# Turning the probabilities of half a step by transfers on the sync queue, in an attention and feed-forward kernel on one core

## The chip, the cores and the metric

The kernel runs on one core of a Trainium2 chip. The metric is the device time of one execution in microseconds (us).

## The reference

Sixteen batches of 256 tokens, 512 wide, go through one block: attention with 16 heads of 32, whose queries come from the normalised tokens and whose keys and values come from a context tensor, and then a gated feed-forward part with a hidden width of 2048.

```
x = x + attention(layernorm(x), ctx, ctx)      # causal, per head: softmax(q k^T * 32**-0.5) v
h = layernorm(x)
x = x + (silu(h Wgate^T) * (h Wup^T)) Wdown^T
```

## The kernel before

**Steps and ticks.** The work is cut into steps. A step does the attention of one set of 32 heads (two batches of 16; a head is 256 queries by 256 keys) and, at the same time, the feed-forward part of the tokens whose attention the step ahead has finished. FIRST has one batch of heads and no feed-forward part. SECOND, with which this case deals, has 32 heads and the feed-forward part of two token tiles of 128. Seven MIDDLE steps (32 heads, four token tiles) follow, then the last ones. A step is walked in ticks t; each tick has three parts. Head t of a step is scored in tick t, so SECOND's two halves are its ticks 0 to 15 and 16 to 31. The heads are counted through the kernel as n = 32 i + t - 16, where i is the step (SECOND is i = 1). Between the attention's instructions TensorE (PE) works through a written list of feed-forward products, 15 in a tick of SECOND. The list of one hidden tile of 128 is 12 gate products, 12 up products and, at every second tile, 12 down products; two hidden tiles take four ticks. In what follows, four ticks that begin with a t divisible by 4 are called a group.

**Every engine has its own list in order.** What an engine does in a tick stands in its function `at` (on SP, the sync engine that issues most transfers, in `attention` and `feed_forward`), and it runs strictly in that order; semaphores tie the engines together. Where SP waits, all that it has yet to issue waits too.

**The probabilities.** In tick t, PE scores head t (L801), VectorE (DVE) masks and takes the maximum (L1040), ScalarE (ACT) takes the exponentials (L1191) into `probs`. For the product with the values the probabilities must be turned (keys on partitions) and split into two float16 parts, a high and a low one. There are two ways:

- On PE (FIRST and SECOND, `on_pe`): one tick later PE turns three 128x128 blocks of `probs` into the PSUM bank `pt_ps` (L812), ACT rounds them into the high part (L1233) and DVE takes the low part from PSUM and that (L1060), both into `pt`.
- By transfer (the steps behind): in tick t ACT rounds the unturned `probs` into `p_parts` (L1240), DVE takes the low part (L1064), both in SBUF, and SP issues one transposing transfer (`turn_probs`, L642 to L647) in its tick t + 1; it lands in `pt_later`, in the memory named `raw`.

In either case PE multiplies head t with the values in tick t + 3, part 1, in SECOND (L831, `LAG_V`). `pt` has three buffers, `p_parts` has three.

**What else SECOND has on its queues.** SECOND splits the feed-forward weights once for all: GpSimd (POOL) subtracts rounded from raw weights into `gu_lo` (L1367) and `dn_lo` (L1377), and PE waits for these (L901, L874). SP loads the raw weights ahead (L575, L578) and stores the low parts to memory for the later steps (L583, L587), 512 KB each; every such store waits for POOL. Before each group SP also copies the split queries and keys into `stacks`, three transfers for each of three heads (`fill_from`, L508; ACT issues the fourth three). In one group SP's list holds nine such fills, a set of four weight transfers (L587, L578, L583, L575) after tick 4m + 1, and a pair (L583, L575) after tick 4m + 3; at t = 24 it also loads the next batch (L541, L542).

Of the kernel before, what the change touches and what calls it, by code (L numbers as in the profile page):

```python
# [37 lines left out]
HEADS, HD = 16, 32  # L38
# [7 lines left out]
H_PAIR = 2 * HEADS  # L46
FILLS = H_PAIR // 4
LAG_T, LAG_V = 1, 3
PT, PT_LATER = 3, 4
# [13 lines left out]
FIRST = Step(range(HEADS, H_PAIR), 2, (2, 3), ())  # L63
SECOND = Step(range(H_PAIR), 2, (0, 1, 2, 3), (2, 3))
# [75 lines left out]
def build(nc, x, ctx, gu_w, dn_w, out):  # L140
# [33 lines left out]
    with ExitStack() as stack:  # L174
# [102 lines left out]
        def heads(i, t):  # L277

            return H_PAIR * i + t - HEADS

        first_dma = 2 * H_PAIR - HEADS
        assert first_dma % PT_LATER == 0
# [4 lines left out]
        def pt_of(n):  # L287

            return pt[:, n % PT] if n < first_dma else pt_later[:, n % PT_LATER]

# [10 lines left out]
        def on_pe(step):  # L301

            return step in (FIRST, SECOND)

        def turns(n):
# [225 lines left out]
        def _(sp):  # L531
# [110 lines left out]
            def turn_probs(i, t):  # L642
                n = heads(i, t)
                sp.wait_ge(p_lo_done, n + 1)
                sp.wait_ge(pv_done, n - PT_LATER + 1)
                sp.dma_start_transpose(pt_of(n), p_parts[:, n % PT].rearrange("p a n -> p (a n)")
                                       ).then_inc(pt_loaded[n % PT_LATER], 16)  # L647

            def attention(i, t, step):
                if t == 3 and step not in (FIRST, LAST):  # L650
                    load_x(i, step)
                if t - 1 in step.heads and not on_pe(step):
                    turn_probs(i, t - 1)
# [92 lines left out]
        def _(pe):  # L746
# [164 lines left out]
            def at(i, t, part, step):  # L911
# [5 lines left out]
                if part == 0 and fill_at(t, step) is not None and not in_pairs(step):  # L917
                    turn_qk(i, fill_at(t, step))
                if part == 1 and on_pe(step) and t - LAG_T in step.heads:
                    turn_probs(i, t - LAG_T)  # L920
# [45 lines left out]
        def _(dve):  # L966
# [154 lines left out]
            def at(i, t, part, step):  # L1121
                if part == 0 and t in step.heads:
                    mask_scores(i, t, step)
                if part == (2 if in_pairs(step) else 1) and fill_at(t, step) is not None:
                    split_qk_lo(i, fill_at(t, step))
                if part == 2 and t - (LAG_T if on_pe(step) else 0) in step.heads:
                    split_probs_lo(i, t - (LAG_T if on_pe(step) else 0))
                for j in gates_ended(t, part, step):
# [57 lines left out]
        def _(act):  # L1186
# [87 lines left out]
            def at(i, t, part, step):  # L1274
                if part == 0 and fill_at(t, step) is not None and not in_pairs(step):
                    split_qk_hi(i, fill_at(t, step))
                if part == 1 and on_pe(step) and t - LAG_T in step.heads:
                    split_probs_hi(i, t - LAG_T)
                if part == 1 and t in step.heads:
                    exponentials(i, t)  # L1280
                    if not on_pe(step):
                        split_probs_hi(i, t)
# [197 lines left out]
```

## Time and profile before

| | us |
|---|---|
| median of 3 runs (1328.35 to 1332.13) | 1328.88 |
| the profiled execution, its own time | 1328.99 |
| its span, first to last instruction | 1327.2 |
| SECOND, second half, ticks 16 to 31 (about 109.6 to 163) | 53.4 |

The granted clock of TensorE is 0.995 over the span, and 1.00 in the whole of SECOND. Times below are counted from the span's start. SECOND ends near 182: MIDDLE's first product starts at 182.65.

### The profile page before, as it was taken

What the parts mean: (1) busy time and instruction counts of PE and PEld (TensorE: products, weight loads), DVE (VectorE), ACT (ScalarE), POOL (GpSimd) and SP (SyncE); (2) the same over time, 40 slices, a digit from 0 to 9 for tenths busy, and PEclk for the clock granted to TensorE, in tenths of its full rate; (3) what the DMA queues carried; (4) which work ended last, traced back from release to release, by engine and by line L of the source; (5) the groups of instructions that cost most, each with busy time, mean ns of one, the idle gap of its engine ahead of it and who ended that gap; (6) DMA issues with size and microseconds to landing.
All of it is one profiled execution on the core that took longest, in us unless ns stands there. A gap on an engine that the chain in (4) does not pass through costs nothing.

```text
span 1327.2 us, 23546 instructions
## 1 busy us (share of the span) xinstructions
PE 1289.8 (97%) x7719; PEld 1069.7 (81%) x7724; DVE 871.0 (66%) x2462; ACT 579.8 (44%) x1223; POOL 421.5 (32%) x459
## 2 busy tenths in 40 slices
PE   6789989999999999999999999999999999999998
PEld 4488878888888888888888888888888888888898
DVE  5787767676676766777677766767567775753312
ACT  5555534552555425444345525554255543521111
POOL 5668822322233312223123221333122231211111
PEclk8999999999999999999999999999999999999999
DMA  8598979885797958988598857979498785932353
GB/s 328 165 331 275 302 220 232 181 201 148 197 222 166 208 149 231 200 187 188 162 220 187 206 149 200 217 163 212 145 229 206 184 193 153 191 109 99 134 193 130
DMA packets 270744, 259.28 MB, mean 195 GB/s; under 512 B 183072, under 2 KB 213280, under 8 KB 270624
## 3 DMA queue, kind: packets, MB, share of 16 engines
q1 hardware_dynamic: 247744, 236.13, 67.2%
q10 hardware_dynamic: 22880, 21.65, 7.0%
q8 instruction: 63, 1.03, 0.3%
q14 instruction: 57, 0.47, 0.1%
HBM read 149.42 MB, written 20.97 MB: 128 GB/s over the span
## 4 chain that ended last, share of the span: by engine, by line
PE 88%; POOL 4%; DMA 2%; issue 2%; DVE 2%; SPq 1%; ACT 1%; DVEq 0%; POOLq 0%; ACTq 0%
PE gate_ps L905 26%; PE up_ps L905 25%; PE down_ps L883 25%; PE pv_ps L831 4%; PE score_ps L801 4%; PE turn_ps L769 2%; POOL gu_lo L1367 2%; DMA x_in<-x_dram 1%; POOL dn_lo L1377 1%; DMA stacks<-split 1%; SPq L508 1%; DVE x_pairs L1118 1%; DMA raw<-dn_dram 0%; PE up_ps L883 0%; DMA x_pairs<-gu_dram 0%
## 5 line engine op out<-in xcount | busy, mean ns | idle before, releaser
L1358 POOL TENSOR_TENSOR h_lo<-h_full,h_hi 128x512 fp32r<-128x512 f32 (+1 forms) x128 | 156.8, 1225 | 534.2 <-ACT h_hi L1268 534.2
L1191 ACT ACTIVATE probs<-probs,neg_max 128x128 f32<-128x128 f32 (+1 forms) x512 | 209.7, 450 | 213.1 <-DVE neg_max L1040 208.5
L1268 ACT ACTIVATE h_hi<-h_full 128x512 fp32r<-128x512 f32 (+1 forms) x144 | 84.2, 585 | 343.0 <-DVE h_full L1102 341.8
L905 PE MATMUL gate_ps<-yt_hi,gu_hi 128*128 128x512 f32 (+1 forms) x576 | 213.0, 370 | 6.6 <-POOL gu_lo L1367 4.0
L905 PE MATMUL gate_ps<-yt_hi,gu_lo 128*128 128x512 f32 (+1 forms) x576 | 216.0, 375 | 0.0
L905 PE MATMUL up_ps<-yt_hi,gu_lo 128*128 128x512 f32 (+1 forms) x576 | 214.8, 373 | 0.0
L905 PE MATMUL gate_ps<-yt_lo,gu_hi 128*128 128x512 f32 (+1 forms) x576 | 211.9, 368 | 0.0
L905 PE MATMUL up_ps<-yt_hi,gu_hi 128*128 128x512 f32 (+1 forms) x576 | 211.9, 368 | 0.0
L905 PE MATMUL up_ps<-yt_lo,gu_hi 128*128 128x512 f32 (+1 forms) x576 | 211.8, 368 | 0.0
L883 PE MATMUL down_ps<-dn_hi,h_hi 128*128 128x512 f32 x498 | 197.2, 396 | 3.2 <-ACT h_hi L1268 2.5
L883 PE MATMUL down_ps<-dn_hi,h_lo 128*128 128x512 f32 x498 | 198.1, 399 | 0.0
L883 PE MATMUL down_ps<-dn_lo,h_hi 128*128 128x512 f32 x498 | 195.5, 393 | 0.0
L1118 DVE TENSOR_TENSOR x_pairs<-x_pairs,down_ps 128x512 f32<-128x512 f32 x221 | 150.2, 683 | 53.7 <-PE down_ps L883 52.3
L1040 DVE CUSTOM_DVE_ANT_0 probs<-score_ps,mask 128x128 f32<-128x128 f32 x472 | 149.3, 353 | 54.0 <-PE score_ps L801 52.0
L1064 DVE SCALAR_TENSOR_TENSOR p_parts<-probs,p_parts 128x384 f16<-128x384 f32 x208 | 129.5, 622 | 73.6 <-ACT p_parts L1240 72.4
L1094 DVE SCALAR_TENSOR_TENSOR h_full<-h_full,gate_ps 128x512 f32<-128x512 f32 (+1 forms) x144 | 90.2, 626 | 74.8 <-ACT h_full L1264 74.7
L1077 DVE TENSOR_REDUCE heads_out<-pv_ps 128x132 f32<-128x396 f32 (+1 forms) x152 | 76.6, 504 | 78.8 <-PE pv_ps L831 59.0
L1102 DVE SCALAR_TENSOR_TENSOR h_full<-h_full,up_ps 128x512 f32<-128x512 f32 (+1 forms) x144 | 89.6, 622 | 58.7 <-PE up_ps L905 58.2
L905 PEld LDWEIGHTS gate_ps<-yt_hi,gu_hi 128*128 128x128 f32 x576 | 109.0, 189 | 22.7 <-DVE h_full L1094 4.9
L905 PEld LDWEIGHTS gate_ps<-yt_hi,gu_lo 128*128 128x128 f32 x576 | 108.7, 189 | 16.5
L905 PEld LDWEIGHTS up_ps<-yt_hi,gu_lo 128*128 128x128 f32 x576 | 108.6, 188 | 16.5
L905 PEld LDWEIGHTS up_ps<-yt_lo,gu_hi 128*128 128x128 f32 x576 | 108.7, 189 | 16.3
(119 smaller groups left out, 1976.1 us busy)
## 6 DMA issues: line engine op xcount, KB each, us to landing
gu_lo<-gu_lo_dram SPq DMA_DIRECT2D x128, 512.0 KB, 4.6
dn_lo<-dn_lo_dram SPq DMA_DIRECT2D x64, 512.0 KB, 4.0
stacks<-split SPq DMA_DIRECT2D x342, 64.0 KB, 2.5
stacks<-split ACTq DMA_DIRECT2D x318, 64.0 KB, 3.2
gu_lo_dram<-gu_lo SPq DMA_DIRECT2D x16, 512.0 KB, 6.7
out_dram<-x_pairs SPq DMA_DIRECT2D x32, 256.0 KB, 4.5
x_in<-x_dram SPq DMA_DIRECT2D x15, 512.0 KB, 4.3
ctx_in<-ctx_dram SPq DMA_DIRECT2D x15, 512.0 KB, 5.2
```

Source lines behind the costliest of these rows:

```text
L801: mm = pe.matmul(score_ps[:, tile * 2 * P:(tile + 1) * 2 * P], s[:, 0, tile * P:(tile + 1) * P], s[:, 1, :], start=True, stop=True)
L883: mm = pe.matmul(down_bank(a, b, step)[:], (h_lo if term == 1 else h_hi)[:, hh, b * P:(b + 1) * P], dn_lo[:, dn_lo_buffer(i, a), hh] if te ...
L905: mm = pe.matmul((gate_ps, up_ps)[u][:, columns(step)], gu_lo[:, gu_lo_buffer(i, a), u, k] if term == 2 else gu_hi[:, a, u, k], (yt_lo if ...
L1040: dve.tensor_tensor_reduce(probs[:, t % 2, lo:hi], scored[:, tile * 2 * P:tile * 2 * P + hi - lo], mask[:, m:], -SCALE, -NEG, ALU.add, ALU ...
L1064: dve.scalar_tensor_tensor(out=p_parts[:, heads(i, t) % PT, 1, :], in0=probs[:, t % 2], scalar=P_SCALE, in1=p_parts[:, heads(i, t) % PT, 0 ...
L1077: dve.tensor_reduce(heads_out[:, n % 2, :, hs[0] % 4:hs[0] % 4 + k, :].rearrange("p q h v -> p h q v"), pv_ps[:, 0:6 * VP * k].rearrange(" ...
L1094: dve.scalar_tensor_tensor(out=hf, in0=hf, scalar=1.0, in1=gate_ps[:, columns(step)], op0=ALU.add, op1=ALU.mult).then_inc(gate_free, 1)
L1102: dve.scalar_tensor_tensor(out=hf, in0=hf, scalar=0.5, in1=up_ps[:, columns(step)], op0=ALU.mult, op1=ALU.mult).then_inc(up_free, 1)
L1118: dve.tensor_tensor(x, x, down_bank(k, tile, step)[:], ALU.add).then_inc(down_free, 1)
L1191: act.activation(p, p, ACT.Exp, bias=neg_max[:, t % 2, tile:tile + 1], scale=-1.0).then_inc(exp_done, 1)
L1268: act.activation(h_hi[:, j % per, columns(step)], h_full[:, j % 2, columns(step)], ACT.Copy).then_inc(h_hi_done, 1)
L1358: pool.tensor_tensor(h_lo[:, j % per, columns(step)], h_full[:, j % 2, columns(step)], h_hi[:, j % per, columns(step)].bitcast(F32), ALU.s ...
```

## The change

The heads of SECOND's second half (n = 32 to 47) are split and turned the way of the later steps: PE's three transposes of each go, ACT's and DVE's splits read `probs` in SBUF and move from tick t + 1 to tick t, and SP issues 16 transposing transfers. They land in the old `pt` buffers (three), since `raw` still holds weights; SP therefore waits for the values product three heads back, in place of four. The values product stays in tick t + 3 and waits for the landing (`pt_loaded`).

```diff
-        first_dma = 2 * H_PAIR - HEADS
+        first_dma, first_later = heads(1, HEADS), 2 * H_PAIR - HEADS
...
-            return pt[:, n % PT] if n < first_dma else pt_later[:, n % PT_LATER]
+            return pt[:, n % PT] if n < first_later else pt_later[:, n % PT_LATER]
...
+        def turned_on_pe(t, step):
+
+            return step is FIRST or (step is SECOND and t < HEADS)
...
-                sp.wait_ge(pv_done, n - PT_LATER + 1)
+                sp.wait_ge(pv_done, n - (PT if n < first_later else PT_LATER) + 1)
...
-                if t - 1 in step.heads and not on_pe(step):
+                if t - 1 in step.heads and not turned_on_pe(t - 1, step):
                     turn_probs(i, t - 1)
...
-                if part == 1 and on_pe(step) and t - LAG_T in step.heads:
+                if part == 1 and t - LAG_T in step.heads and turned_on_pe(t - LAG_T, step):
                     turn_probs(i, t - LAG_T)
...
-                if part == 2 and t - (LAG_T if on_pe(step) else 0) in step.heads:
-                    split_probs_lo(i, t - (LAG_T if on_pe(step) else 0))
+                if part == 2 and t - LAG_T in step.heads and turned_on_pe(t - LAG_T, step):
+                    split_probs_lo(i, t - LAG_T)
+                if part == 2 and t in step.heads and not turned_on_pe(t, step):
+                    split_probs_lo(i, t)
...
-                    if not on_pe(step):
+                    if not turned_on_pe(t, step):
                         split_probs_hi(i, t)
```

The added lines move the numbers of those behind them by four on SP and PE: L508 becomes L512, L646 becomes L650, L831 becomes L835.

SP's list before, from the set of four weight transfers after tick 21 to the first fills of tick 25 (`dn_lo_dram`, `gu_lo_dram` are the stores, `raw` and `x_pairs` the weights' buffers, `x_in` and `ctx_in` the next batch):

```order
L587 DMA dn_lo_dram<-dn_lo 128x1024 [waits dn_lo_done]
L578 DMA raw<-dn_dram 128x1024
L583 DMA gu_lo_dram<-gu_lo 128x1024 [waits gu_lo_done]
L575 DMA raw<-gu_dram 128x1024
L541 DMA x_in<-x_dram 128x2x512 [waits turned,v_ready]
L542 DMA ctx_in<-ctx_dram 128x2x512
L583 DMA gu_lo_dram<-gu_lo 128x1024 [waits gu_lo_done]
L575 DMA x_pairs<-gu_dram 128x1024
L508 DMA stacks<-gu_lo 32x2x256 [waits turn_lo_done,scores_done]
```

The same stretch of SP's list with the change, one row further:

```order
L591 DMA dn_lo_dram<-dn_lo 128x1024 [waits dn_lo_done]
L582 DMA raw<-dn_dram 128x1024
L587 DMA gu_lo_dram<-gu_lo 128x1024 [waits gu_lo_done]
L579 DMA raw<-gu_dram 128x1024
L650 DMA_TRANSPOSE pt<-p_parts 128x6x128 [waits pv_done,p_lo_done] x2
L545 DMA x_in<-x_dram 128x2x512 [waits turned,v_ready]
L546 DMA ctx_in<-ctx_dram 128x2x512
L587 DMA gu_lo_dram<-gu_lo 128x1024 [waits gu_lo_done]
L579 DMA x_pairs<-gu_dram 128x1024
L650 DMA_TRANSPOSE pt<-p_parts 128x6x128 [waits pv_done,p_lo_done]
L512 DMA stacks<-gu_lo 32x2x256 [waits turn_lo_done,scores_done]
```

Heads 22 and 23 are turned behind the set of four, head 24 behind the pair and ahead of the fills.

PE's list before in tick 25, around the values product of head 22:

```order
L883 MATMUL down_ps<-dn_lo,h_hi 128x512
L812 MATMUL pt_ps<-ident,probs 128x128 [waits p_lo_done,exp_done]
L812 MATMUL pt_ps<-ident,probs 128x128 x2
L831 MATMUL pv_ps<-v_parts,pt 128x99 [waits pv_reduced,p_lo_done]
L831 MATMUL pv_ps<-v_parts,pt 128x99 x5
L883 MATMUL down_ps<-dn_hi,h_lo 128x512 [waits h_lo_done]
```

The same place in tick 25 with the change:

```order
L887 MATMUL down_ps<-dn_lo,h_hi 128x512
L835 MATMUL pv_ps<-v_parts,pt 128x99 [waits pv_reduced,pt_loaded1]
L835 MATMUL pv_ps<-v_parts,pt 128x99 x5
L887 MATMUL down_ps<-dn_hi,h_lo 128x512 [waits h_lo_done]
```

The transposes of head 24 are gone, and the values product waits for a landing in place of DVE's split.

## Rows read from the trace of the kernel before

**Rows 1.** the page's first lines: span, then busy time of each engine

```profile
span 1327.2 us, 23546 instructions
...
PE 1289.8 (97%) x7719; PEld 1069.7 (81%) x7724; DVE 871.0 (66%) x2462; ACT 579.8 (44%) x1223; POOL 421.5 (32%) x459
```

**Rows 2.** stretches of SECOND's second half: us, busy per engine, PEclk, DMA share, GB/s

```profile
109.60:163.00 53.40, 49.88 (x417) 46.32 (x415) 42.48 (x146) 27.33 (x68) 44.28 (x61) 1.00 0.89 294
...
123.00:136.40 13.40, 12.79 (x111) 12.00 (x110) 10.86 (x39) 7.10 (x18) 12.19 (x18) 1.00 0.91 294
136.40:149.80 13.40, 11.97 (x102) 10.98 (x101) 9.77 (x36) 5.37 (x13) 10.43 (x15) 1.00 0.98 325
```

**Rows 3.** waits, 110 to 172: who, for whom, us in total, times, longest

```profile
POOL dn_lo L1377 <- PE down_ps L883: 7.7, 4, 2.6
...
PE gate_ps L905 <- POOL gu_lo L1367: 1.6, 3, 0.6
```

**Rows 4.** timeline of PE: start, us, line, operation; in brackets the idle time ahead

```profile
128.64 0.44 PE L831 MATMUL pv_ps<-v_parts,pt 128*128 128x99 bf16 x6
...
131.02 0.49 PE L812 MATMUL pt_ps<-ident,probs 128*128 128x128 f32 x3
131.34 0.43 PE L831 MATMUL pv_ps<-v_parts,pt 128*128 128x99 bf16 x6
...
134.23 0.36 PE L905 MATMUL gate_ps<-yt_hi,gu_hi 128*128 128x256 f32 x1 [0.61 <-POOL gu_lo L1367]
...
142.04 0.43 PE L831 MATMUL pv_ps<-v_parts,pt 128*128 128x99 bf16 x6
...
157.35 0.44 PE L831 MATMUL pv_ps<-v_parts,pt 128*128 128x99 bf16 x6
...
170.12 0.44 PE L831 MATMUL pv_ps<-v_parts,pt 128*128 128x99 bf16 x6
```

**Rows 5.** timeline of SP's queue: start and us of issuing

```profile
112.81 0.33 SPq L583 DMA_DIRECT2D gu_lo_dram<-gu_lo  x1
113.18 0.43 SPq L575 DMA_DIRECT2D x_pairs<-gu_dram  x1
113.73 5.85 SPq L508 DMA_DIRECT2D stacks<-gu_lo  x9
119.62 0.71 SPq L587 DMA_DIRECT2D dn_lo_dram<-dn_lo  x1
...
121.92 0.50 SPq L575 DMA_DIRECT2D raw<-gu_dram  x1
126.18 0.33 SPq L583 DMA_DIRECT2D gu_lo_dram<-gu_lo  x1
```

**Rows 6.** the transposing transfers of all later steps: issuing ns min/median/max, landing

```profile
L646 SPq DMA_TRANSPOSE raw<-p_parts x208: 1210/1246/2702, 186.4 to 1175.7; - x104
...
DMA to landing us min/median/max: 2.7/3.8/8.4
```

**Rows 7.** timeline of SP's queue in a MIDDLE step

```profile
304.60 1.25 SPq L646 DMA_TRANSPOSE raw<-p_parts  x1
305.90 1.89 SPq L508 DMA_DIRECT2D stacks<-split  x3
```

**Rows 8.** transfers issued 119 to 123, KB each, us to landing

```profile
raw<-gu_dram SPq DMA_DIRECT2D x1, 512.0 KB, 8.5
```

**Rows 9.** fills issued 140.2 to 146.6, and those of the whole span

```profile
stacks<-gu_lo SPq DMA_DIRECT2D x9, 64.0 KB, 7.2
...
stacks<-split SPq DMA_DIRECT2D x342, 64.0 KB, 2.5
```

**Rows 10.** a stretch that holds one transposing transfer alone; columns as in group 2

```profile
579.50:580.90 1.40, 1.40 (x8) 1.14 (x7) 0.50 (x4) 1.37 (x4) 0.71 (x1) 1.00 0.71 141
```

**Rows 11.** DVE's low split, on PSUM and on SBUF: ns min/median/max

```profile
L1060 DVE SCALAR_TENSOR_TENSOR pt<-pt_ps,pt x48: 509/547/558, 17.5 to 168.5; 128x384 f16<-128x384 f32 x48
...
L1064 DVE SCALAR_TENSOR_TENSOR p_parts<-probs,p_parts x208: 548/558/1522, 185.8 to 1175.1; 128x384 f16<-128x384 f32 x104
```

**Rows 12.** the fullest stretch of the DMA engines, columns as in group 2

```profile
142.00:152.00 10.00, 7.94 (x73) 7.33 (x72) 8.02 (x26) 4.93 (x13) 9.58 (x14) 1.00 1.05 360
```

More of the change, by code:

```diff
@@ L1276, in at @@
                     split_qk_hi(i, fill_at(t, step))
-                if part == 1 and on_pe(step) and t - LAG_T in step.heads:
+                if part == 1 and t - LAG_T in step.heads and turned_on_pe(t - LAG_T, step):
                     split_probs_hi(i, t - LAG_T)
```

## The prediction, written before the changed kernel was run

> **What bounds the kernel now.** I read three views of SECOND's second half. The busy times by stretch come first: in the 53.4 us from tick 16 to tick 31 PE is busy for 49.9 us, POOL for 44.3 and DVE for 42.5, and the 16 DMA engines show a share of 0.89 [rows 1]. That is 13.35 us for each group of four ticks. Then the waits: PE loses only 1.6 us to POOL's low weights, and POOL 7.7 us to PE's down products [rows 2]. So PE sets the pace and POOL stands close behind it: one instruction that finds PE ready 0.61 us early is shown in [rows 3]. Last, SP's queue, which no busy time counts. A group of before takes it 6.3 us for nine fills (the eight sets of SECOND run from 5.79 to 6.89; one of 5.85 is shown), 2.80 us for the set of four weight transfers (119.62 to 122.42) and 0.80 for the pair (112.81 to 113.61) [rows 4]. That is 9.9 us of 13.35, and behind the set SP sits from 122.42 to 126.18 until POOL's next weights are there [rows 4]. SP has 3.4 us to spare in a group, and this is what the change spends.
>
> **What the change removes.** PE's three transposes of a head hold it from 131.02 to 131.34 [rows 3], so 0.32 us; 16 heads give 5.1 us. If nothing else moved, POOL would stop PE from taking all of it. POOL is busy 11.1 us of a group on average, and it may not run ahead of PE's products, so a group could shrink from 13.35 to some 12.5 at best. ACT and DVE do the same two splits as before, a tick earlier and from SBUF: DVE's median goes from 547 to 558 ns [rows 10]. ACT's (490 to 524 ns by its groups, no row) is as small, and ACT is busy only 27 of 53 us [rows 1]. I cost both at nothing. What hides them is that DVE has 11 us of slack in the stretch [rows 1]; with that gone they would cost some 0.05 us a head, under 1 us in all.
>
> DVE's split has a tail, though: 558 ns in the middle but 1522 at most [rows 10], and where it starts 0.23 us behind a POOL instruction of 1.14 us it takes 1.33 us [rows 11]. The version on PSUM never took over 558 ns, with POOL busy for five sixths of the time. So beside POOL a split costs up to 0.8 us more on DVE, and may hold POOL back by its own 0.56 us. The Trainium skill says the same in its page "SBUF — State Buffer" (the shared port between VectorE and GpSimd): an operation of VectorE with both inputs in SBUF and a GpSimd operation that reads SBUF exclude each other for a whole instruction, and the later one waits. By that rule all 16 splits would lock against POOL; it speaks against the change, and the trace agrees. In numbers from the rows: 16 x 0.56 = 9.0 us more on POOL's 44.3 is 53.3 of 53.4 us, a POOL without slack. In DVE's time it is at most 16 x 0.8 = 13 us, on 42.5. This alone takes away PE's gain; a group would stay near 13.4.
>
> **What it adds on SP's queue.** A transposing transfer takes SP 1246 ns to issue in the middle, never under 1210, and 1.30 us from its start to the next start behind it [rows 5, 6]. Four in a group are 5.2 us. 9.9 + 5.2 = 15.1 us of issuing in a group of 13.35: the queue no longer fits, and SP becomes what sets the pace. I walk it through from SP's free moment at 113.6 [rows 4]; head 16's two splits, some 0.55 us each, let it start at about 114.2 (an estimate). Order and durations: transfer 1.3, three fills 2.1, transfer 1.3, six fills 4.2, set of four 2.8, transfer, transfer, pair 0.8, and again. Head 18 is then issued at 114.2 + 1.3 + 2.1 + 1.3 + 4.2 + 2.8 = 125.9. Head 22 comes 15.1 later, at 141.0; head 26 at 157.05, since tick 24 has the next batch's two loads between (0.95 us by SP's timeline); head 30 at 171.65, the last set lacking one load (0.5 us).
>
> These four are the late ones, each behind a set of four 512 KB transfers. How late they land no row shows; the bounds are these. From below: transposing transfers landed 3.8 us after issue in the middle, in steps with less traffic [rows 5]. From above: the weight load issued last in such a set took 8.5 us [rows 7]; a transfer issued 0.5 us behind it, in the same queue, has 8.0 left and its own 1.0 us of work, so 9. That transfers wait behind earlier ones of their queue is seen in fills: 7.2 us behind the batch loads and weights, 2.5 in the middle of all [rows 8]. I take 8.5, near the upper row, and 7.1 for head 30, with one 512 KB load less ahead (1.4 us).
>
> So heads 18, 22, 26, 30 land at 134.4, 149.5, 165.5 and 178.8. PE wants them for the values products of ticks 21, 25, 29 and 33, which before started at 128.64, 142.04, 157.35 and 170.12 [rows 3]. The delays are 5.8, 7.5, 8.2 and 8.7 us. PE stands at each of them and everything behind in its list stands too. Does SP wait for others in between, which would lengthen the walk? After the landing at 134.4, PE does tick 22's score some 1.5 us later; mask, exponentials and splits take another 3 us, so head 22 is ready at about 139 and SP comes for it at 141.0. POOL's weights for the set of four are ready some 4 us after the landing, at 138.5, and SP comes at about 139. They are close, but SP is the later. What is late next is the batch load of tick 24: issued near 143.6 in place of 137.4, landing 7.5 us later at 151 or so, while DVE wants it at about 150; one us on DVE, with SP still behind.
>
> **What it adds on the DMA engines.** One transfer alone takes a share of 0.71 of 1.40 us [rows 9], 0.99 us of all 16 engines. Sixteen are 15.9. Before, the stretch needed 0.89 x 53.4 = 47.5 us [rows 1]; the sum is 63.4, in 53.4 + 8.7 = 62.1 us. That is a share of 1.02, which the engines reach: 1.05 over ten us at their fullest [rows 12]. So this bound, (63.4 / 1.05) = 60.4 us or +7.0, lies just inside SP's, and at a share of 1.00 it gives +10.0.
>
> The Trainium skill, "Advanced Engine Details and Errata" (X-Bar Transpose), holds that on trn2 transposing transfers are as fast as ordinary ones, 350 to 400 GB/s. The row moved 0.20 MB in 0.99 us, near 200 GB/s. At 375 GB/s sixteen would be 8.4 us, the sum 55.9, and the DMA bound +2.5 us; the measured row decides, and SP's walk would remain either way.
>
> **The sum.** Behind tick 33 nothing of the change is left: the last values product, the closing of the heads and the step's last products follow as before, so the delay of tick 33 is that of the end. SP's walk gives +8.7 and the DMA engines between +7 and +10; with neither quite free of gaps I take +9. Against the profiled execution's own 1328.99 us (the median is 1328.88) this gives 1338.0.
>
> **The rivals.**
> - **Faster (0.07).** SP keeps up, and PE pockets part of its 5.1 us. That needs the four transfers of a group in SP's 3.4 spare us, so at 0.85 us each or less, or landings early enough that a queue 1.7 us longer in each group still stays within the two ticks (some 6 us) between issue and use. The floor of 12.5 us a group gives 4 x 0.85 = 3.4 us: 1325.5. Against it: no transfer was issued in under 1210 ns [rows 5]. "DMA: Bandwidth & Descriptors" in the Trainium skill (issuing engines are not separate queues) calls the time to initiate a transfer usually small beside the transfer; here it is 1.25 us beside 0.99, so the trace does not agree.
> - **No change (0.13).** The transfers come late but hardly too late, and POOL, locked out by DVE's splits, takes what PE saved. With the lower bound of landing, 3.8 us, head 18 lands at 129.7, 1.1 us late, and if SP's fills then run at their fastest (5.8) the group is 14.6. That still gives 170.4 + 3.8 = 174.2, or +4; only with the last delay hidden too does it fall inside 0.3%, so 1329 to 1333.
> - **Slower, by SP's queue and the DMA engines (0.68, the forecast).** 1333 to 1343: from landings of 4 us to landings of 9 and a DMA share of 1.00.
> - **Slower by far (0.12).** The two tight spots above join in: SP waits for head 24's or 25's splits, DVE's splits are held up by POOL by 0.8 us, and PE, SP and DVE then wait for each other in a ring. One us more in each of four groups, and 2 to 3 for a batch that comes late to tick 28, give +16: 1345, up to 1350.
>
> **How the numbers follow.** About 0.3% (4 us) is what a measurement of this kernel tells from no change. Faster 0.07; same 0.13; slower 0.80. The range takes in the forecast's own 1333 to 1343, the top of the no-change case and the lower part of the last: 1332 to 1347.
>
> **What would show it.** In the changed profile: nine fills, a set, a pair and four transposing transfers back to back on SP from 114 to 172, with no wait for POOL of over 1 us; PE idle before L835, released by the transposing transfer, 2 to 5 us once in each group, and hardly elsewhere; values products of ticks 21, 25, 29, 33 near 134, 149, 165 and 179; a DMA share of about 1 over 110 to 172; the steps from MIDDLE on unchanged but shifted. I would be wrong if SP's issuing overlaps (transfers closer than 1.2 us), if transposing transfers overtake the weight loads (landing in under 5 us behind a set of four), or if PE's idle time sits before the gate products with POOL as releaser; then POOL's lock is the cause and the loss is small.

## The result, and the profile after

The changed kernel takes 1346.51 us (median of 4 runs, 1344.06 to 1347.8); the kernel before, run beside it, 1328.62. The ratio is 1.0123, 95% interval [1.0109, 1.0136]: 16 us slower by the ratio, 18 by the medians, where +9 was forecast. The time lies just inside the range of 1332 to 1347; the forecast's own 1333 to 1343 does not hold it.

**How the groups are numbered.** In the text of the prediction the group numbers 1 to 10 stand one too low: its [rows 1] are Rows 2 above, its [rows 2] are Rows 3, and so on to its [rows 10], which are Rows 11. Its [rows 12] are Rows 12. Its [rows 11] are two rows that do not stand above: the split on DVE that starts 0.23 us behind a POOL instruction in the first MIDDLE step. They are shown here, POOL's and DVE's timeline of the kernel before:

```profile
201.52 1.14 POOL L1347 TENSOR_TENSOR v_rest<-ctx_in,v_parts 128x512 f32<-128x512 f32 x1 [3.61 <-ACT v_parts L1251]
```

```profile
201.75 1.33 DVE L1064 SCALAR_TENSOR_TENSOR p_parts<-probs,p_parts 128x384 f16<-128x384 f32 x1
```

From here on groups are named by the numbers they bear above.

**The span.** The first lines of the changed kernel's page, to be held against [rows 1]:

```profile
span 1346.0 us, 23466 instructions
...
PE 1294.8 (96%) x7671; PEld 1071.8 (80%) x7676; DVE 874.1 (65%) x2462; ACT 581.5 (43%) x1223; POOL 424.1 (32%) x459
```

The span is 18.8 us longer. Busy times have hardly moved: the change is a matter of idle time.

**Where PE stands.** The waits of 110 to 195 (who, for whom, us in total, times, longest), after:

```profile
PE pv_ps L835 <- DMA pt<-p_parts: 14.5, 4, 5.7
POOL dn_lo L1383 <- DMA raw<-dn_dram: 8.6, 3, 3.9
POOL gu_lo L1373 <- PE up_ps L909: 6.1, 3, 3.6
```

PE waits four times, once in each group, for a transposing transfer. POOL, whose low weights before waited for PE alone [rows 3], now waits three times for raw weights: they too come late. The four values products on PE's timeline are those of heads 18, 22, 26 and 30; in [rows 4] they start at 128.64, 142.04, 157.35 and 170.12:

```profile
133.95 0.45 PE L835 MATMUL pv_ps<-v_parts,pt 128*128 128x99 bf16 x6 [4.33 <-DMA pt<-p_parts]
...
152.67 0.68 PE L835 MATMUL pv_ps<-v_parts,pt 128*128 128x99 bf16 x6 [5.65 <-DMA pt<-p_parts]
...
170.60 0.45 PE L835 MATMUL pv_ps<-v_parts,pt 128*128 128x99 bf16 x6 [2.20 <-DMA pt<-p_parts]
...
186.48 0.44 PE L835 MATMUL pv_ps<-v_parts,pt 128*128 128x99 bf16 x6 [2.29 <-DMA pt<-p_parts]
```

They are late by 5.3, 10.6, 13.3 and 16.4 us; 5.8, 7.5, 8.2 and 8.7 were forecast. (Some 1.1 us of each was there before the change begins to act: tick 16's scores start at 110.74 in this execution and at 109.62 in that of before.) MIDDLE's first product follows at 199.51 in place of 182.65, 16.9 us later; the rest of the kernel adds 1.9 us to that.

**SP's queue** is what the four landings hang on. Its timeline after (start, us of issuing):

```profile
115.47 1.33 SPq L650 DMA_TRANSPOSE pt<-p_parts  x1
116.93 1.91 SPq L512 DMA_DIRECT2D stacks<-gu_lo  x3
118.95 1.23 SPq L650 DMA_TRANSPOSE pt<-p_parts  x1
120.22 4.08 SPq L512 DMA_DIRECT2D stacks<-gu_lo  x6
124.34 1.41 SPq L591 DMA_DIRECT2D dn_lo_dram<-dn_lo  x1
125.80 0.42 SPq L582 DMA_DIRECT2D raw<-dn_dram  x1
126.28 0.78 SPq L587 DMA_DIRECT2D gu_lo_dram<-gu_lo  x1
127.10 0.46 SPq L579 DMA_DIRECT2D raw<-gu_dram  x1
127.66 3.66 SPq L650 DMA_TRANSPOSE pt<-p_parts  x2
131.37 0.57 SPq L587 DMA_DIRECT2D gu_lo_dram<-gu_lo  x1
131.99 0.56 SPq L579 DMA_DIRECT2D x_pairs<-gu_dram  x1
132.64 2.00 SPq L650 DMA_TRANSPOSE pt<-p_parts  x1
...
142.34 0.59 SPq L591 DMA_DIRECT2D dn_lo_dram<-dn_lo  x1
```

From 115.47 to 132.64 there is no gap of 0.2 us, as forecast. But one walk takes 17.2 us, not 15.1: the two transfers behind the set of four take 3.66 us together, where the two ahead of it take 1.33 and 1.23. The store that opens the set starts at 124.34 and 142.34 here, 18.0 us apart; in [rows 5] the first stands at 119.62. All sixteen in one row, their issuing in ns (min/median/max):

```profile
L650 SPq DMA_TRANSPOSE pt<-p_parts x16: 1225/1392/2354, 115.5 to 183.4; - x16
```

What was issued from 127.5 to 128 and from 144 to 145.2, with KB and us to landing; the first pair of rows is head 18's, the second head 22's:

```profile
raw<-gu_dram SPq DMA_DIRECT2D x1, 512.0 KB, 6.1
pt<-p_parts SPq DMA_TRANSPOSE x1, 6.2
...
raw<-gu_dram SPq DMA_DIRECT2D x1, 512.0 KB, 7.7
pt<-p_parts SPq DMA_TRANSPOSE x1, 7.8
```

The transfer lands 6.2 and 7.8 us after its issue, 0.1 later, counted from its own issue, than the weight load issued just ahead of it.

**The stretch as a whole**, columns as in [rows 2]:

```profile
109.60:182.00 72.40, 56.95 (x421) 51.59 (x421) 50.19 (x154) 32.85 (x77) 53.39 (x68) 0.91 0.96 267
...
149.80:163.00 13.20, 9.37 (x64) 8.89 (x64) 8.15 (x25) 4.19 (x11) 8.65 (x12) 0.74 1.14 292
```

The DMA share is 0.96 where 1.02 was forecast, so as a mean the engines are not the limit; around the batch loads they read 1.14. TensorE's clock, 1.00 through all of SECOND before, is granted at 0.74 of full in 149.8 to 163, behind the 5.65 us that PE stood still: from 152 to 158 it is at its lower level, 1.2 GHz.

### The profile page after: what moved, and what is told of

Same layout as the page of the kernel before. It is cut to its first block, busy times and chain, and to the rows that moved or that the text cites. A ratio compares the mean times of both kernels' runs of the same rounds, so it can differ in the third digit from the quotient of the medians.

```text
span 1346.0 us, 23466 instructions
## 1 busy us (share of the span) xinstructions
PE 1294.8 (96%) x7671; PEld 1071.8 (80%) x7676; DVE 874.1 (65%) x2462; ACT 581.5 (43%) x1223; POOL 424.1 (32%) x459
## 4 chain that ended last, share of the span: by engine, by line
PE 87%; POOL 3%; DMA 3%; DVE 3%; issue 2%; ACT 1%; SPq 1%; ACTq 0%; DVEq 0%; POOLq 0%
PE gate_ps L909 25%; PE up_ps L909 25%; PE down_ps L887 24%; PE pv_ps L835 5%; PE score_ps L805 4%; PE turn_ps L773 2%; DMA pt<-p_parts 2%; POOL gu_lo L1373 1%; DMA raw<-gu_dram 1%; POOL dn_lo L1383 1%; DVE x_pairs L1122 1%; PE score_ps L752 1%; PE up_ps L887 0%; SPq L512 0%; DMA x_pairs<-gu_dram 0%
## 5 line engine op out<-in xcount | busy, mean ns | idle before, releaser
L1068 DVE SCALAR_TENSOR_TENSOR p_parts<-probs,p_parts 128x384 f16<-128x384 f32 x224 | 141.8, 633 | 78.2 <-ACT p_parts L1246 77.0
L1246 ACT ACTIVATE p_parts<-probs 128x384 f16<-128x384 f32 x224 | 117.4, 524 | 17.8 <-DMA pt<-p_parts 10.7
L909 PEld LDWEIGHTS gate_ps<-yt_lo,gu_hi 128*128 128x128 f32 x576 | 110.6, 192 | 15.4
```

The lines of the kernel that those rows point to most:

```text
L909: mm = pe.matmul((gate_ps, up_ps)[u][:, columns(step)], gu_lo[:, gu_lo_buffer(i, a), u, k] if term == 2 else gu_hi[:, a, u, k], (yt_lo if ...
L1068: dve.scalar_tensor_tensor(out=p_parts[:, heads(i, t) % PT, 1, :], in0=probs[:, t % 2], scalar=P_SCALE, in1=p_parts[:, heads(i, t) % PT, 0 ...
L1246: act.activation(p_parts[:, n % PT, 0, :], probs[:, t % 2], ACT.Copy, scale=P_SCALE).then_inc(p_hi_done, 1)
```

## The experiments

Each is an edit of the kernel before (5 and 6) or of the changed one, run beside the kernel before; 9 and 12 put two edits together. For comparison the ratio is also given as us more than before (ratio less one, times 1329). SECOND's second half is meant throughout.

| edit | ratio [95%] | us more |
|---|---|---|
| the change itself | 1.0123 [1.0109, 1.0136] | 16.3 |
| issued by ACT | 1.0162 [1.0121, 1.0203] | 21.5 |
| a third of the fills moved to ACT | 1.0090 [1.0064, 1.0117] | 12.0 |
| set of four behind the third head | 1.0097 [1.0071, 1.0123] | 12.9 |
| PE kept busy | 1.0118 [1.0092, 1.0145] | 15.7 |
| before + 16 transposing transfers | 1.0091 [1.0069, 1.0114] | 12.1 |
| before + tiny transfers in the same 16 places | 1.0048 [1.0030, 1.0067] | 6.4 |
| one block turned of six | 1.0085 [1.0066, 1.0103] | 11.3 |
| raw weights' loads cut | 1.0071 [1.0053, 1.0089] | 9.4 |
| fills moved and set behind | 1.0062 [1.0045, 1.0079] | 8.2 |
| first two heads of each group only | 1.0038 [1.0026, 1.0050] | 5.1 |
| last two heads of each group only | 1.0049 [1.0032, 1.0066] | 6.5 |
| first two heads, and fills moved | 1.0043 [1.0030, 1.0055] | 5.7 |

**1. Another queue.** ScalarE issues the sixteen transfers, at the start of the next tick.

```diff
-                if t - 1 in step.heads and not turned_on_pe(t - 1, step):
+                if step is not SECOND and t - 1 in step.heads and not turned_on_pe(t - 1, step):
...
+            def turn_probs(i, t):
+                n = heads(i, t)
+                act.wait_ge(p_lo_done, n + 1)
+                act.wait_ge(pv_done, n - PT + 1)
+                act.dma_start_transpose(pt_of(n), p_parts[:, n % PT].rearrange("p a n -> p (a n)")
...
+                if part == 0 and step is SECOND and t - 1 in step.heads and not turned_on_pe(t - 1, step):
+                    turn_probs(i, t - 1)
```

> The changed kernel, but ScalarE issues the 16 transposing transfers of the second half (at the start of the next tick), not the sync engine. Same bytes, same waits. Theory 1, the sync engine's queue is overfull: its list is back to 9.9 us a group, the transfers go out right after the splits, so most of the 17.9 us loss goes; ScalarE takes some 21 us more of issuing on 27 busy of 53, which is tight: 1330 to 1336 us. Theory 2, the DMA engines are full: bytes and window are the same, so it stays at 1342 or above. Theory 3, TensorE's stalls cost twice since its clock falls: follows whichever takes the stalls away.

Measured: 1352.93 us, ratio 1.0162. It has the longest time of all, though its interval meets that of the change. ACT's queue (start and us of issuing) in this kernel:

```profile
123.31 4.57 ACTq L1197 DMA_TRANSPOSE pt<-p_parts  x1
...
162.34 4.52 ACTq L1197 DMA_TRANSPOSE pt<-p_parts  x1
...
169.19 1.33 ACTq L1197 DMA_TRANSPOSE pt<-p_parts  x1
```

The long ones follow right behind SP's set of four (SP's store opens it at 120.96), in three of the four groups; in the fourth, two fills that ACT issues just ahead take 2.02 us together and the transfer 1.42. Elsewhere most take ACT 1.23 to 1.43 us. So the hold-up is not only in SP's own list: with SP's 2 MB on their way, issuing from ACT's queue is slow too, and ACT's exponentials and `h_hi` wait behind it (20.7 us of `ACT h_hi` with no releaser in this kernel's waits). PE's waits for landings do fall, from 14.5 to 7.7 us; what is won there is lost on ACT. The first theory's 1330 to 1336 falls with this run. That SP's list is not the bound does not follow, since ACT became one. The Trainium skill, "DMA: Bandwidth & Descriptors" (issuing engines are not separate DMA queues), says that transfers started by different engines end up on the same 16 DMA engines and interleave. The 4.57 us fit that, though they show a slow issue and not the sharing itself.

**2. SP relieved.** ACT issues the third fill of each head (twelve of 64 KB more), SP issues 2.1 us less in a group.

```diff
-                    if step is SECOND:
+                    if step is SECOND and t - 2 < HEADS:
                         fill_from(sp, i, filled_at(i, t - 2, step), 2)
...
-                if part == 2 and filled_at(i, t - 1, step) is not None and step is not SECOND:
+                if part == 2 and filled_at(i, t - 1, step) is not None and (step is not SECOND or t - 1 >= HEADS):
                     fill_stack(i, filled_at(i, t - 1, step))
```

> The changed kernel, with the third fill of each group (three transfers) issued by ScalarE in the second half, not by the sync engine. Traffic unchanged, the sync queue 2.1 us shorter in each of four groups. Theory 1 (queue): the period of a group falls from the measured 17 to 18 us to about 15 to 16, so 5 to 8 us less: 1339 to 1342 us. Theory 2 (DMA engines): 1345 to 1347, unchanged.

Measured: 1342.84 us, ratio 1.0090. PE's waits for landings fall from 14.5 to 8.7 us:

```profile
PE pv_ps L835 <- DMA pt<-p_parts: 8.7, 4, 3.7
```

Less was gained than the first theory's 5 to 8 us, and the interval just meets that of the change; PE's waits and edit 9 below bear the direction out. SP's load counts, and is not all. SP, relieved, now waits for DVE's splits 8.3 us in all, against 4.6 in the changed kernel.

**3. Order within SP's list.** The set of four stands one tick later, behind the third head's transfer.

```diff
-                    feed_forward(i, t - 1, step)
+                    late = step is SECOND and t > HEADS and t - 1 in step.heads
+                    if late and t % 4 == 3:
+                        feed_forward(i, t - 2, step)
+                    if not (late and t % 4 == 2):
+                        feed_forward(i, t - 1, step)
```

> The changed kernel, with the set of four 512 KB weight transfers issued behind the transposing transfer of the third head of a group and not ahead of it. Nothing is taken from queue or engines, only the order changes. If the late landing comes from standing behind the set (2.5 us of issuing and 2 MB of transfers), the third head lands about 5 us earlier relative to TensorE: 1338 to 1342 us. If the length of the queue per group is all that counts, the loop only shifts: 1344 to 1347. If the weights become late for GpSimd, slower than 1347.

Measured: 1345.01 us, ratio 1.0097; the interval meets that of the change, so a gain is not shown. The waits say why there is little: PE gains 2.0 us on landings, while POOL and DVE lose more on weights and batch.

```profile
POOL dn_lo L1387 <- DMA raw<-dn_dram: 15.7, 4, 6.9
PE pv_ps L839 <- DMA pt<-p_parts: 12.5, 5, 3.9
DVE in_stats L979 <- DMA x_in<-x_dram: 6.0, 1, 6.0
```

**4. The clock.** Eighteen idle 512-column products (`DUMMIES`) ahead of the four values products keep PE busy while it waits.

```diff
+                    if step is SECOND and HEADS + 1 < t < H_PAIR + 2 and t % 4 == 1:
+                        for n in range(DUMMIES):
+                            pe.matmul(pt_ps[:], ident[:].bitcast(BF16)[:, 0:P], mask[:].bitcast(BF16), ...
```

> The changed kernel, with 18 idle matmuls of 512 columns (about 4 us) on TensorE ahead of the values products of ticks 21, 25, 29 and 33, where it otherwise waits 2.2 to 5.7 us. If the fall of TensorE's clock behind the waits (0.50 to 0.8 in the stretches behind them, where before shows 1.00) costs time of its own, 3 to 5 us less: 1342 to 1344 us. If the clock's fall is hidden in the sync queue's pace, no change at 1346; if the 4 us are longer than some waits, up to 4 us slower.

Measured: 1346.7 us, ratio 1.0118. The stretch 110 to 190 in this kernel and in the changed one:

```profile
110.00:190.00 80.00, 72.33 (x507) 57.95 (x509) 50.55 (x158) 30.73 (x72) 51.96 (x66) 0.96 0.96 264
```

```profile
110.00:190.00 80.00, 62.26 (x465) 56.34 (x464) 52.55 (x162) 33.60 (x79) 55.76 (x71) 0.91 0.96 271
```

The granted clock goes from 0.91 to 0.96 and the time stays. This fits products that run faster and only arrive earlier at the next wait. The test has a cost of its own, though: at heads 18 and 26 the values product starts 0.8 and 0.9 us behind its landing, since the added products are not through. A gain of some 2 us from the clock could be hidden by that and by the interval. What is shown is that keeping the clock up does not give the loss back.

**5. and 6. The parts of the cost, put onto the kernel before.** Both leave the probabilities to PE as before. The fifth adds the sixteen transposing transfers in their places, out of zeroed buffers, and no compute engine waits for a landing in this half. The sixth puts two tiny transfers (16 rows of 32 bytes) in each of these places: issue time, hardly any traffic. SP itself waits in both for the added transfer two places back to land, which it does not do in the changed kernel.

```diff
+            def idle_transfer(i, t):
...
+                if k >= 2:
+                    sp.wait_ge(idle[k % 2], 16 * IDLE_COPIES * (k // 2))
...
+                if step is SECOND and t - 1 in step.heads and t - 1 >= HEADS:
+                    idle_transfer(i, t - 1)
```

> The kernel before, which keeps turning on TensorE, with 16 transposing transfers added at the places where the change has them on the sync queue, from a zeroed buffer into a spare one; nobody on TensorE waits for them. This is the change's load on queue and DMA engines without the wait for the landing. If the wait of the values product is what costs (theory 1 as predicted), the fills and weights have some us of slack and it stays under 1335 us. If queue and engines are full and make the fills and weights late by themselves, 1338 to 1346.

> The kernel before, with two tiny transfers (16 rows of 32 bytes) in each of the same 16 places: about 1.2 us of issuing for a head, as a transposing transfer has, and no traffic. Theory 1 (the sync queue's length): 14.5 to 15 us of issuing in a group of 13.35 makes fills and weights late, +3 to +6: 1332 to 1335 us. Theory 2 (DMA engines): 1329 to 1331, no change.

Measured: 1342.9 us, ratio 1.0091, inside the second theory's 1338 to 1346; and 1337.96 us, ratio 1.0048, above the 1332 to 1335 of the queue's length. The tiny transfers cost 6.4 us, the transposing ones 12.1, the change 16.3. These are not clean shares of the 16.3. Both kernels keep the 5.1 us of PE's transposes that the change removes, and SP's wait for its own added transfers costs queue time in both, 4.2 us in the fifth and 4.4 in the sixth:

```profile
SPq L660 <- DMA p_parts<-p_parts: 4.4, 3, 2.3
```

Its longest, 2.3 us, stands ahead of the second group's set of four and of the batch. So issue time alone may be worth less than 6.4 us, by an amount that no run tells. In the kernel with tiny transfers the compute engines wait for no landing of these:

```profile
POOL dn_lo L1403 <- DMA raw<-dn_dram: 12.9, 3, 6.5
DVE in_stats L989 <- DMA x_in<-x_dram: 7.2, 1, 7.2
...
PE score_ps L819 <- DVE neg_max L1058: 6.4, 1, 6.4
```

All that stands behind in SP's list comes late: raw weights for POOL, and the next batch, for which DVE waits 7.2 us with the masks of the heads queued behind that wait, so that PE waits 6.4 us for its maximum. This is the part that the prediction missed, and edit 10 shows it without SP's extra wait. SP's timeline of the same kernel shows the other:

```profile
124.45 3.22 SPq L662 DMA_DIRECT2D p_parts<-p_parts  x4
```

Two tiny transfers take 1.17 us elsewhere (112.79), so four would be 2.34; behind the set they take 3.22, though they move 2 KB together. So issuing there is held up for tiny transfers too.

**7. and 8. Traffic taken away.** The seventh turns only the first 128x128 block of each head's six (most of these heads' turned probabilities are then stale). The eighth cuts the raw weights' loads to a sixteenth (the weights' low parts come from stale data).

```diff
+                if step is SECOND:
+                    sp.dma_start_transpose(pt_of(n)[:, 0:1], p_parts[:, n % PT].rearrange("p a n -> p (a n)")[:, 0:P]
...
-                sp.dma_start(buffer, gu_w[j].rearrange("p u k n -> p (u k n)")).then_inc(loaded, 16)
+                c = 2 * kd * P if j < 9 else 64
+                sp.dma_start(buffer[:, 0:c], gu_w[j].rearrange("p u k n -> p (u k n)")[:, 0:c]).then_inc(loaded, 16)
```

> The changed kernel, but each of the 16 transfers turns one block of 128x128 and not six, so most of the turned probabilities of these heads are stale. A sixth of the transposing traffic, the same number of instructions. Theory 2 (DMA engines): 13 us of engine time less, so 1332 to 1337 us. Theory 1 (queue): depends on the time to issue; if that stays at 1.2 us or more, 1342 to 1346; if it falls with the size, the two theories are not told apart here, but the price of issuing is then known.

> The changed kernel, but the raw weights loaded in the second half (three of 512 KB in a group) are cut to a sixteenth, so the weights' low parts are made from stale data. Same instructions on every queue, some 4 us less of DMA engine time in a group of 17. Theory 2 (DMA engines): the period falls to 14 or 15 us, 1333 to 1338 us. Theory 1 (queue length alone): 1343 to 1346.

Measured: 1343.4 us, ratio 1.0085, and 1340.74 us, ratio 1.0071. The seventh lies where the theory that issuing decides has it; the eighth lies between its two theories (1338 and 1343), so bytes ahead matter more than the first allowed. Five sixths of the transposing traffic gone give 5.0 us; a block in place of six still takes 1.20 us to issue in the middle and 1.11 at the least. As in edit 2, SP waits longer for DVE's splits once the traffic is eased:

```profile
SPq L651 <- DVE p_parts L1072: 10.6, 8, 2.1
```

Fewer bytes of loads ahead give 6.9: the pair behind the set is then issued in 2.81 us, not 3.66.

```profile
126.73 2.81 SPq L652 DMA_TRANSPOSE pt<-p_parts  x2
```

**9. Edits 2 and 3 together**, their two diffs in one kernel.

> Two edits together that alone gave 3.7 and about 1.5 us less than the changed kernel: a third of the fills is issued by ACT, and the set of four weight transfers stands behind the third head's transfer. If the two costs (issuing on SP, place behind the set) are separate and add: 1340 to 1342. If the shorter queue also takes away the wait for the late down weights that the moved set brought: 1334 to 1338. If the moved set's late weights decide: 1343 or more.

Measured: 1338.46 us, ratio 1.0062, so 8.2 us more than before. The two alone gave 4.3 and 3.4 us; 16.3 less both is 8.6. As ratios they just add, though in absolute time the run lies under the 1340 forecast for that case. PE's waits for landings fall to 4.6 us, DVE's for the batch is 3.0. Of the versions with all sixteen transfers it is the fastest, and still slower than before.

**10. and 11. Half of the heads.** Only two of each four heads go by transfer, the others stay on PE.

```diff
-            return step is FIRST or (step is SECOND and t < HEADS)
+            return step is FIRST or (step is SECOND and (t < HEADS or not t % 4 < 2))
```

> Only heads 16, 17, 20, 21, ... 28, 29 of the step (the first two of each group of four) are turned by transfers; the other eight stay on TensorE. Their transfers stand on SP's queue ahead of the fills and between the fills and the set of four, where runs so far show them issued in 1.25 to 1.33 us, never directly behind the set. Theory 1 (SP's queue holds more than it can issue in a group, and what stands behind the set is dear): 6.3 + 2.8 + 0.8 + 2 x 1.3 = 12.5 us of a group of 13.35, so the queue keeps up; the heads behind the set wait for no landing. TensorE saves 8 x 0.32 = 2.6 us at most: 1326 to 1331, not slower than before by more than 0.2%. Theory 2 (each transposing transfer costs by its traffic or its landing, half of them cost half): 1328.6 + 9 = 1335 to 1339.

> The reverse: only the last two heads of each group (18, 19, 22, 23, ... 30, 31) are turned by transfers, the two that SP issues directly behind its set of four weight transfers. Theory 1: two items of 3.7 us together in place of two of 1.3, 6.3 + 2.8 + 0.8 + 3.7 = 13.6 us of 13.35, so the queue falls behind by little more than nothing in each group, but the first two landings behind the set come late for their product as before the queue drifts (issue near 125.9, landing 6 us later, product due at 128.6): 3 us late once, some 1334 to 1339, clearly above the kernel with the first two heads. Theory 2 (count and traffic alone): the same time as the kernel with the first two heads, within 2 us.

Measured: 1334.37 us, ratio 1.0038 (first two), and 1337.66 us, ratio 1.0049 (last two, `t % 4 >= 2`). For the first two heads neither theory holds: 1334.37 is above the 1326 to 1331 of a queue that keeps up and just under the other's 1335 to 1339. The intervals overlap: half the transfers cost three to four tenths of the whole, and that the last two cost more, as the first theory had it, is not shown. What they stand in front of does differ. Issuing in the kernel with the first two, and in that with the last two:

```profile
L657 SPq DMA_TRANSPOSE pt<-p_parts x8: 1232/1360/2193, 114.1 to 163.4; - x8
```

```profile
L657 SPq DMA_TRANSPOSE pt<-p_parts x8: 1211/2496/4294, 123.6 to 174.6; - x8
```

A median of 1.36 us ahead of the set and 2.50 behind it, up to 4.29. With the last two PE waits for landings, 4.9 us. With the first two it never does, and SP waits for no landing of a transposing transfer either; there the loss goes over the late loads:

```profile
POOL dn_lo L1392 <- DMA raw<-dn_dram: 4.3, 3, 2.9
...
DVE in_stats L982 <- DMA x_in<-x_dram: 2.9, 1, 2.9
...
PE score_ps L812 <- DVE neg_max L1051: 2.9, 1, 2.9
```

The store that opens the set is issued at 122.74, against 119.62 before: 3.1 us later (3.3 counted from the scores of tick 16), and SP has spare time behind the set, which is of no use to what stands ahead of it.

**12. The first two heads, with the fills moved.** Edits 2 and 10 in one kernel; that should have put the set back in its place.

> Heads 16, 17, 20, 21, ... 28, 29 turned by transfers as in the kernel with the first two heads of each group, and the third fill of each head issued by ACT as in the kernel that relieved SP. SP then has per group 9 x 0.65 - 2.1 = 3.8 to 4.2 us of fills + 2.8 + 0.8 + 2.5 = 9.9 to 10.3 us, what it had before the change (9.9). Theory 1 (the kernel with the first two heads loses its 5 us because two transposing transfers push the set of four, and so the raw weights and the next batch, 2.5 to 3 us later on SP): the set is issued within 0.5 us of the time in the kernel before, POOL waits for no raw weights, and the time is 1326 to 1330. Theory 2 (the loss is the transfers' own traffic on the DMA engines, which slows the loads whenever they are issued): POOL still waits 3 us or more for raw weights or the batch lands late, and the time stays at 1332 to 1335.

Measured: 1336.51 us, ratio 1.0043; neither theory holds whole, and the time is above both ranges. The set is only in part back in its place: counted from the scores of tick 16 it opens 11.8 us later here, against 10.0 before and 13.3 in edit 10. POOL no longer waits for raw weights at all and the batch is 0.9 us late, as the first said, and yet the time stays, as the second said. The profile shows where. PE's timeline has a stop of 2.58 us at the values product of head 24, with no releaser named:

```profile
152.39 0.66 PE L842 MATMUL pv_ps<-v_parts,pt 128*128 128x99 bf16 x6 [2.58 <-issue]
```

Head 24's transfer is the one behind the set, the batch and the pair. SP issued it here:

```profile
141.56 1.42 SPq L657 DMA_TRANSPOSE pt<-p_parts  x1
```

and this is its row among the issues of 141.5 to 142 (us to landing):

```profile
pt<-p_parts SPq DMA_TRANSPOSE x1, 10.7
```

141.56 and 10.7 make 152.3, where the product starts 0.1 us later. Behind eight transfers of 512 KB, issued from 134.91 to 140.45, a transfer of 0.20 MB lands 10.7 us after its issue. The other part is POOL, twice 1.28 us of PE's time in this kernel:

```profile
120.98 0.36 PE L916 MATMUL gate_ps<-yt_hi,gu_hi 128*128 128x256 f32 x1 [1.28 <-POOL gu_lo L1382]
```

PE waits for POOL at the gates 3.6 us in all here, against 1.6 before: freed of transposes it arrives earlier, and POOL's weights do not. None of the versions beats the kernel before.

## Why the prediction was right or wrong

**Right: the sign and the place.** PE is idle before L835, once in each group, released by the transposing transfers of heads 18, 22, 26 and 30; SP's queue is full: from 115 to 185 it waits for another engine 6.0 us in all. That POOL keeps PE from the 5.1 us of its transposes, as argued from POOL's 44.3 us, no run isolates. Edit 12, where half of them are gone, points that way: PE's waits at the gates for POOL grow by 2.0 us.

**Right in direction, too large in size: DVE's splits beside POOL.** The prediction allowed up to 0.8 us more on each split. DVE's low split of these sixteen heads in the changed kernel, ns min/median/max:

```profile
L1068 DVE SCALAR_TENSOR_TENSOR p_parts<-probs,p_parts x16: 510/762/1099, 114.9 to 180.2; 128x384 f16<-128x384 f32 x16
```

Its median is 762 ns against 547 on PSUM [rows 11]. The four that fall where POOL is idle take 0.55 or 0.56 us, the twelve beside a busy POOL 0.51 to 1.10. The Trainium skill, "SBUF — State Buffer" (who interferes with whom), says that a VectorE instruction with two SBUF inputs contends with a GpSimd instruction that reads SBUF. The four and the twelve agree with that, but for the one of 0.51 us. All sixteen are 3.2 us longer together than at 547 ns, where the prediction allowed 13. On POOL's side little shows: four gate weights take 3.00 to 3.35 us in this stretch, before mostly 3.0 and twice 3.19 and 3.45. The 9.0 us that were added to POOL's 44.3 are not seen. What the lock would cost in a kernel without the late transfers no run isolates.

**Wrong: the time a transfer takes to issue.** The step that failed is "1.30 us from its start to the next start behind it ... Four in a group are 5.2 us", and with it the group of 15.1 us. The figure was read in MIDDLE, from transfers with no set of four ahead of them. Here half of them stand right behind 2 MB of weights, and there the pair takes 3.66, 3.75, 3.72 and 3.87 us. From 115.47 to 132.64, counted from each start to the next, the four transfers take 6.4 us, not 5.2; the set of four 3.3, not 2.80; the pair 1.3, not 0.80; the nine fills 6.1, not 6.3. That is 17.2 in place of 15.1 (to a tenth), and issue times of heads 18, 22, 26 and 30 of 127.7, 144.9, 163.9 and 181.1 in place of 125.9, 141.0, 157.05 and 171.65 (some 1.1 us of each difference was there before the change acts). Edits 1, 6 and 11 show this hold-up in three different kernels; what in the chip causes it, no run shows.

**Wrong the other way: the landing.** It was taken as 8.5 us, 7.1 for head 30; it was 6.2, 7.8, 6.7 and 5.4. At head 18 the two errors cancel (+5.3 against +5.8), so that the delay came out near the forecast by luck. From head 22 on the longer walk adds up.

**Missed: who else waits on SP.** "The batch late by one us, with SP still behind" is all that the prediction says of other loads. In the changed kernel POOL stands 8.6 us for raw weights; in edit 10, where no engine waits for a landing of these transfers, the late weights and the late batch go with a loss of 5.1 us from eight transfers alone. Edits 5 and 6 lose 12.1 and 6.4 us while PE waits for no such landing, though SP's extra wait is in both. How much of the change's own 16.3 us goes this way stays open.

**The DMA engines.** Forecast at a share of 1.02 for 62 us, they show 0.96 over 72.4. They set no floor as a mean, but they are not free of blame: taking bytes away gives 5.0 and 6.9 us (edits 7, 8), and PE's waits for landings fall from 14.5 us to 11.6 and 10.2.

**Behind tick 33** nothing more was forecast. 16.9 of the span's 18.8 us are there when MIDDLE's first product starts; about 2 us more go behind it: the windows of the changed kernel show the clock there at its lower level, behind the idle end of SECOND, where it was 1.00 before.

```profile
196.00:200.00 4.00, 3.02 (x10) 2.33 (x10) 3.12 (x8) 1.03 (x3) 0.00 (x0) 0.50 0.43 119
```

That these 2 us are the clock's is argued from this row and not tested.

**The rivals.** "Slower by far", 1345 to 1350, had the number. The measured time lies inside the whole range only by 0.5 us, and only because the range took in the low part of this rival; the forecast's own sum is about half of what was measured. (The no-change rival's 170.4 adds up to 170.2 by its own terms; its +4 stands.) The rival's cause, a ring of PE, SP and DVE waiting for each other's splits, had a part of at most a few us here:

```profile
SPq L650 <- DVE p_parts L1068: 4.6, 5, 1.1
```

That is part of why the later walks take 19.0 and 17.2 us, and no run takes it apart from the hold-up. Where SP's list or the traffic was eased, the same wait grew, to 8.3 us in edit 2 and 10.6 in edit 7. So the ring stands close behind the queue and may bound what such easing gives back.

## What to carry to other kernels

Cost an item added to a busy DMA queue three times: its issue time, read behind the same kind of transfers that will stand ahead of it; its landing, behind the bytes in flight there; and the delay of every load that stands behind it in the list, with whoever waits for these. Spare time in a queue's period helps only what stands behind the spare time. Moving small work off the engine that sets the pace may gain nothing while another engine feeds it at nearly the same pace; this case points that way and does not isolate it.

## What the runs showed of the hardware

- Issuing a transposing transfer takes 1.21 to 1.25 us at its quickest and hardly depends on its size (1.20 in the middle and 1.11 at the least for one block of six). Right behind four transfers of 512 KB it takes 2.19 to 2.35 us on SP in the changed kernel and up to 4.29 in edit 11, and up to 4.57 us on ACT.
- The hold-up falls on tiny transfers too: four of 512 bytes in 3.22 us, where two take 1.17.
- A transfer of 0.20 MB issued behind eight of 512 KB lands 10.7 us later, behind a set of four (the last of them lacks one) 5.4 to 7.8 us later, with little ahead 2.8 to 3.9 us.
- With a mean DMA share of 0.75 (edit 6, 110 to 190), and hardly a byte more than before, the kernel still loses 6.4 us: engines that are not full as a mean do not make an added item free.
- DVE's low split on SBUF takes 0.55 or 0.56 us where POOL is idle and up to 1.10 beside a busy POOL.
